# Moving the shared expert's down projection and an in projection to other places between the units of a selective-scan stage

**Trace summary.** One profiled execution on the slowest core, in us unless ns is written; L12 is line 12 of the kernel. 1 busy time (PEld: TensorE's weight loads), 2 busy tenths in 40 slices (PEclk: granted clock), 3 DMA queues, 4 the chain that ended last, 5 costly groups with the idle time before them and its releaser, 6 DMA issues.

```text
span 1559.0 us, 13944 instructions
## 1 busy us (share of the span) xinstructions
PE 1263.5 (81%) x4244; PEld 701.1 (45%) x4244; DVE 1413.8 (91%) x1462; ACT 835.8 (54%) x1341; POOL 794.4 (51%) x413
## 2 busy tenths in 40 slices
PE   6785687799699868987869999889998889923888
PEld 2322232343244324442526666566665666612444
DVE  4999999999999999988896999999899999977894
ACT  5754747564765456534864765546655444423442
POOL 0465456545654553350464455655556655565642
PEclk7898899999989988998978999999999999975999
DMA  7354456535553543350465678666887877854531
GB/s 252 96 135 128 106 129 142 140 103 143 140 137 91 146 129 102 91 164 23 94 177 186 237 257 259 234 249 234 268 244 234 280 258 283 267 161 139 164 106 55
DMA packets 99835, 264.27 MB, mean 170 GB/s; under 512 B 10833, under 2 KB 11345, under 8 KB 93617
## 3 DMA queue, kind: packets, MB, share of 16 engines
q1 hardware_dynamic: 87936, 225.36, 49.4%
q0 software_dynamic: 11440, 37.50, 7.2%
q10 hardware_dynamic: 384, 0.52, 0.1%
HBM read 233.73 MB, written 29.62 MB: 169 GB/s over the span
## 4 chain that ended last, share of the span: by engine, by line
DVE 42%; PE 24%; issue 9%; DMA 6%; POOL 5%; ACT 2%; DVEq 0%; SPq 0%; ACTq 0%; POOLq 0%
DVE state L1615 18%; DVE banks L1607 12%; PE banks L1108 8%; PE banks L1119 3%; DMA expert_w<-in_moe_w 3%; PE banks L1018 3%; POOL state L448 2%; DMA ys_d<-expert_out 2%; DVE y_scan L1626 2%; PE banks L1261 2%; PE banks L1067 1%; PE banks L1075 1%; PE banks L1087 1%; DVE du L1331 1%; DVE small L1385 1%
## 5 line engine op out<-in xcount | busy, mean ns | idle before, releaser
L448 POOL TENSOR_TENSOR state<-state,bc_rows 128x1024 f32<-128x1024 f32 x256 | 606.6, 2371 | 659.3 <-DVE banks L1607 659.2
L1018 PE MATMUL banks<-state,ident 128*128 128x512 f32 x640 | 338.1, 660 | 118.2 <-POOL state L448 118.2
L1615 DVE TENSOR_TENSOR_SCAN state<-decay,banks 128x1024 f32<-128x1024 f32 x176 | 402.1, 2285 | 7.0 <-ACT decay L673 1.7
L1607 DVE TENSOR_TENSOR banks<-du,bc_rows 128x1024 f32<-128x1024 f32 x256 | 315.2, 1231 | 12.8 <-issue 0.5
L1108 PE MATMUL banks<-z_gate,expert_w 128*128 128x256 f32 (+1 forms) x1504 | 287.1, 349 | 6.4 <-DMA expert_w<-in_moe_w 5.7
L1108 PEld LDWEIGHTS banks<-z_gate,expert_w 128*128 128x128 f32 x1504 | 251.5, 192 | 61.2 <-issue 21.3
L1018 PEld LDWEIGHTS banks<-state,ident 128*128 128x128 f32 x640 | 121.3, 204 | 307.9 <-POOL state L448 194.4
L673 ACT ACTIVATE decay<-delta,neg_a 128x511 f32<-128x511 f32 x352 | 230.7, 712 | 53.9 <-DVE state L1615 45.9
L1615 DVE TENSOR_TENSOR_SCAN state<-expert_w,banks 128x1024 f32<-128x1024 f32 x80 | 182.9, 2286 | 6.8 <-ACT expert_w L673 4.2
L1119 PE MATMUL banks<-expert_w,hidden 128*128 128x512 f32 x316 | 156.9, 612 | 2.9 <-DVE hidden L1636 2.9
L1626 DVE TENSOR_TENSOR y_scan<-y_scan,state 128x1024 f32<-128x1024 f32 x96 | 118.4, 1234 | 3.3 <-POOL state L448 3.3
(11 more groups left out here) (303 smaller groups left out, 1590.5 us busy)
## 6 DMA issues: line engine op xcount, KB each, us to landing
bc_rows<-bc_d SPq DMA_DIRECT2D x208, 512.0 KB, 5.0
expert_w<-in_moe_w SPq DMA_DIRECT2D x48, 1536.0 KB, 9.0
ys_d<-expert_out SPq DMA_DIRECT2D x32, 512.0 KB, 10.2
ctx_t<-in_ctxT SPq DMA_DIRECT2D x8, 512.0 KB, 6.8
x_res<-in_x SPq DMA_DIRECT2D x4, 1024.0 KB, 10.7
xn_d<-y_scan SPq DMA_DIRECT2D x4, 1024.0 KB, 7.4
ys_d<-expert_out SPq DMA_DIRECT2D x15, 256.0 KB, 9.5
out_x<-x_res SPq DMA_DIRECT2D x3, 1024.0 KB, 5.6
```

The costliest lines, as they stand in the source:

```text
L448: nc.gpsimd.tensor_tensor(W[:, c % 4], W[:, c % 4], bcast2(BC[:, u, 1, :]), ALU.mult).then_inc(mulc_done, 1)
L1018: mm = nc.tensor.matmul(PS[:, m], ID[:, :], W[:, c % 4, m, :], start=False, stop=True, skip_group_check=True)
L1607: nc.vector.tensor_tensor(drive(s), DU[:, s % 2, 2 * h:2 * h + 2, :], bcast2(BC[:, u, 0, :]), ALU.mult).then_inc(mulb_done, 1)
L1615: nc.vector.tensor_tensor_scan(flat(W[:, c % 4]), flat(DAS[c % da_slots(s, i)]), flat(drive(s)), 0.0, ALU.mult, ALU.add).then_inc(scan_don ...
```

**Starting point.**

| what | value |
|---|---|
| median of 3 runs | 1559.55 us (1554.24 to 1560.78) |
| profiled execution | 1560.78 us, span 1559.0 us |
| busy share of the span | VectorE (DVE) 91%, TensorE (PE) 81%, ScalarE 54%, GpSimd 51% |
| mean granted TensorE clock | 0.922 |
| `mul_b` (L1607) | mean 1231 ns |
| scan (L1615) | mean 2285 ns |
| gate, two instructions (L1402, L1403) | mean 1198 and 1214 ns |
| one `scan_add` (L1409) | mean 733 ns |
| one `shared_add` (L1650) | mean 741 ns |
| `stats`, four statistics (L1385) | mean 678 ns each |
| stage 3, turn 0: first `mul_b` | starts at 467.55 us |
| stage 3, turn 1: first `mul_b` | starts at 507.59 us |

**Computes.**

```python
# scan of one layer, ctx is the context
x = in_proj(ctx); u = silu(causal_conv4(x) + conv_b)
dt_lo, B, C = split(x_proj(u)); delta = softplus(dt_proj(dt_lo) + dt_proj_b)
for t in range(512):                      # 512 channels x 16 states
    state = state * exp(delta[t] * A) + (delta[t] * u[t]) * B[t]
    y[t] = sum_n(state * C[t])
y = (y + D * u) * silu(z)                 # z is layernorm(x)
# layer 0, feed-forward part
x = x + tanh(g_xattn[0]) * scan0(ctx, layernorm(x))
h = layernorm(x)
w, sel = route(h)                         # 4 of 16 experts
shared = silu(h @ shared_gate.T) * (h @ shared_up.T) @ shared_down.T
x = x + tanh(g_ffn[0]) * (experts(h, w, sel) + shared)
# layer 1: a scan again, then a dense part with low-rank experts
```

**Change tried.** On TensorE, in turn 0 of stages 1 to 4, the second half of the in projection comes ahead of the first sum instead of behind the second; where there is a shared expert to finish (stages 2 to 4), the first half of its down projection comes ahead of it too, and the second half moves from the start of turn 1 to behind the sixth sum of turn 0. The transposes and the last two convolutions move by one unit. On VectorE the gate moves from behind unit 2 to behind unit 3, `shared_hidden` from 3 to 2, and the shared additions from behind unit 7, and unit 2 of turn 1, to behind units 3 and 7.

```diff
--- before.py
+++ after.py
@@ -1134,36 +1134,34 @@
                 if f >= 0:
                     conv(p, 0)
                     conv(p, 1)
+                if g >= 0:
+                    shared_out(g, (0, 1))
                 if f >= 0:
+                    in_proj(p, 1)
                     pe.wait_ge(yg_done, f + 1)
                 sum_skip(s, 0)
                 for c in range(HPT):
                     sum_state(s, 0, c)
                     if f < 0 and c in (1, 2):
                         conv(p, c - 1)
-                    if c == 0 and f >= 0:
+                    if c == 1 and f >= 0:
                         if g >= 0:
-
-                            pe.wait_ge(shh_ready, IT * (g + 1))
+                            pe.wait_ge(shacc, QT * g + 2)
                         y_transposes(f, Y[:, yslot(f)], (0, 1))
-                    if c == 1 and f >= 0:
-                        in_proj(p, 1)
+                    if c == 2 and f >= 0:
                         y_transposes(f, Y[:, yslot(f)], (2, 3))
-                    if c == 3 and g >= 0:
-                        pe.wait_ge(xacc, QT * (f + 1))
-                        shared_out(g, (0, 1))
                     if c == 3 and f < 0:
                         in_proj(p, 1)
-                    if f >= 0 and c in (4, 5) or f < 0 and c in (5, 6):
-                        conv(p, c - (2 if f >= 0 else 3))
+                    if f >= 0 and c in (3, 4) or f < 0 and c in (5, 6):
+                        conv(p, c - (1 if f >= 0 else 3))
+                    if c == 5 and g >= 0:
+                        pe.wait_ge(xacc, QT * (f + 1))
+                        shared_out(g, (2, 3))
                 if s == NB:
                     break
                 for i in range(1, TURNS - 1):
                     for c in range(HPT):
                         sum_state(s, i, c)
-                        if i == 1 and c == 0 and g >= 0:
-                            pe.wait_ge(shacc, QT * g + 2)
-                            shared_out(g, (2, 3))
                         if i == 1 and c == 1:
                             x_proj(p)
                         if i == 1 and c in (4, 7):
@@ -1186,9 +1184,6 @@
             s, f, p = NB, NB - 1, NB + 1
             for c in range(HPT):
                 sum_state(s, 1, c)
-                if c == 0:
-                    pe.wait_ge(shacc, QT * (f - 1) + 2)
-                    shared_out(f - 1, (2, 3))
                 if c == 1:
                     pe.wait_ge(shacc, QT * f)
                     norm_transposes(f, XN, (0, 1))
@@ -1681,10 +1676,13 @@
                         first_sum(1)
                     if c == 1:
                         delta_u(s, 1)
-                    if c == 2 and f >= 0:
-                        dve.wait_ge(w_free, HS * s + PRE_W)
-                        gate_halves(f)
-                    if c == 3 and g >= 0:
+                    if c == 3:
+                        if f >= 0:
+                            dve.wait_ge(w_free, HS * s + PRE_W)
+                            gate_halves(f)
+                        if 0 <= g:
+                            shared_add(g, (0, 1))
+                    if c == 2 and g >= 0:
                         shared_hidden(g, 1)
                     if c == 4 and f >= 0:
                         scan_add(f, (0, 1), 0)
@@ -1692,15 +1690,13 @@
                         scan_add(f, (2, 3), 0)
                         dve.wait_ge(xacc, QT * (f + 1))
                         stats(f)
-                    if c == 7 and g >= 0:
-                        shared_add(g, (0, 1))
+                if g >= 0:
+                    shared_add(g, (2, 3))
                 if s == NB:
                     break
                 for i in range(1, TURNS - 1):
                     for c in range(HPT):
                         unit(s, i, c)
-                        if i == 1 and c == 2 and g >= 0:
-                            shared_add(g, (2, 3))
                         if i == 2 and c in (6, 7):
                             step_round(p, c - 6)
                 if f >= 0:
@@ -1729,8 +1725,6 @@
             norm_bias(2 * f + 1)
             for c in range(HPT):
                 unit(s, 1, c)
-                if c == 2:
-                    shared_add(f - 1, (2, 3))
             route(f, s, flat(SM[:, :, :]), T1, T2)
             shared_hidden(f, 0)
             slots()
```

**After the run.** The kernel now needs 0.7% more time.

The changed kernel takes 1570.81 us (median of 6 runs), the kernel before 1560.64 us in the same runs: a ratio of 1.007, with a 95% interval of 1.0047 to 1.0095. The profiled execution has a span of 1568.1 us. VectorE's busy time is 1415.7 us (1413.8 before) and TensorE's 1262.5 us (1263.5 before), so no work came or went.

A forecast was written before the change was run, and what follows sets the result against it. The prediction took VectorE to bound the five scan stages; waits of 4.5 + 2.2 + 2.2 + 1.8 + 3 x 2 us, less 3.7 us given back, made 13 us more. It forecast 1572 us, range 1560 to 1583 us.

The forecast's parts named there:

- new waits come at the fifth scan of each stage: Stages' fifth scan on VectorE: it overwrites a state buffer TensorE must first have summed, so it waits for that sum.
- what matters is how much TensorE work stands ahead of the first sum: Stages' first state sum: the change puts two 3.60 us projection halves ahead of it on TensorE, 7.1 us inserted in stage 3.
- Stage 3 was forecast at 4.5 us: Stage 3, fifth scan: TensorE already late, first sum ends at about 493.7, VectorE there at 489.2, waiting some 4.5 us.
- For stages 2 and 4 it said 2.2 us: Stages 2 and 4: estimated waits of 2.2 us; in stage 2 TensorE had 2.4 us idle before the skip sum.
- Stage 1 was forecast to wait 1.8 us more: Stage 1: gate comes one unit later and nothing covers the two sums behind it, about 1.8 us more wait.
- a wait of 2 us a stage for the second down projection: End of turn 0, stages 2 to 4: TensorE needs about 21.3 us from the first sum, VectorE 18.9; wait near 2 us.
- 3.7 us given back from the old waits of the shared additions: Shared additions: their waits in the kernel before, 3.7 us over these stages, vanish.
- The sum of 13 us: Whole kernel, time added: 4.5 + 2.2 + 2.2 + 1.8 + 3 x 2 - 3.7 = 13 us.
- The strongest way to the other side: TensorE catches up as the projection overlaps VectorE's work; no new wait, only 3.7 us vanish: 1556 us; no chance of its own.

**Why the prediction was right in its size and only in part in its cause.**

The main cause of the slowdown is the gate on VectorE, which stands one unit later. TensorE's skip sum and first state sum wait for it, and the fifth scan, which overwrites the first state buffer, waits for them; the multiply and scan of one unit (3.5 us), which used to run behind the gate, now run ahead of it and no longer cover the sums. The second cause, in stages 2 to 4, is the TensorE work put ahead of the sums: there the in projection ends 1.3, 2.0 and 1.3 us behind the gate.

Three measurements size the two. Stage 1 with only its gate put back takes 141.3 us instead of 145.2, and its wait falls from 4.6 to 0.7 us: there the gate is the whole loss. In stages 2 to 4 the waits are 8.4 us; with the in projection out from ahead of the sums, and the second down projection back in turn 1, 4.3 us of them stay, all behind the gate. By this reckoning some 8.1 of the 12.2 us of added waits are the gate's and 4.1 the in projection's. And in the kernel before, the gate's move (with the second shared hidden product, 1.3 us of cover, moved ahead of the gate as in the change) made the fifth scan wait 20.5 us in stages 1 to 4 instead of 0.8 and gave a ratio of 1.0125, 2.4 us of the wait in stage 2 being the half clock that followed the longer idle time; while the in projection ahead of the sums, alone, gave 3.1 us of such waits, 2.5 of them in stage 3, and a ratio of 0.9988. The parts do not add up: the whole change has 13.0 us of waits and a ratio of 1.007, less than the gate's move alone, since the projections fill TensorE's idle time ahead of the gate (the skip sum of stage 2 takes 1.88 us there, and 3.78 us at half clock with the gate's move alone), and the first shared addition, moved behind the gate, covers 1.4 us.

Not shown is what the gate put back in stages 2 to 4, with all else left, would give: as the projection ends last there, it should by these times free nothing, so the gate's share in those stages shows only once the projection is out of the way. Open too is what the first down projection ahead of the sums costs by itself; it was not tried alone.

- The prediction said that VectorE bounds these stages, that no work is added, and that new waits come at the fifth scan of each stage, for TensorE's first sum. Right: its waits went from 0.8 to 13.0 us, and VectorE's busy time from 1413.8 to 1415.7 us.
- It said that what matters is how much TensorE work stands ahead of the first sum, and reckoned with the gate's later place in stage 1 only. This step failed in part. TensorE's work does end last in stages 2 to 4 of the changed kernel, but not by much. With the in projection taken out from ahead of the sums in stages 2 to 4 the kernel took 1579.83 us (ratio 1.0129), not less than the changed kernel's 1570.81 (1.007): the waits of the fifth scan stayed at 3.1, 1.4 and 3.1 us, TensorE idled 2.0 us until the gate came in stages 2 and 4 and then ran its sums at a lower clock, and the second pair of additions waited 13.6 us instead of 3.7. With the second down projection out of turn 0 too, the fifth scan still waited 1.4 us in each of the three stages. Of the waits of 2.6, 3.3 and 2.6 us those 1.4 us a stage belong to the gate, and 1.2, 1.8 and 1.2 us to the in projection.
- Stage 3 was forecast at 4.5 us and measured at 3.3. The order of the chain was right (convolutions, down projection, in projection, skip sum, first sum without a gap), but TensorE was less late than in the kernel before: its convolutions end 14.3 us after the stage's first multiply (486.5 against 472.2), 15.5 us before (483.1 against 467.6). For stages 2 and 4 it said 2.2 us; 2.6 were measured.
- Stage 1 was forecast to wait 1.8 us more and waits 3.8 us more (4.6 against 0.8). The mechanism was right, the gate one unit later with little to cover the two sums: with the gate of stage 1 put back the stage takes 141.3 us instead of 145.2, while the in projection stays ahead. The term was mis-sized, it seems because the two sums were reckoned at full clock: 1.98 and 1.88 us, less the multiply (1.23) and the wait of before (0.8), give the 1.8. The kernel before already showed the skip sum of that stage at 3.71 us behind 6.91 us of idle; with the gate later it took 3.78, at a granted clock of 0.50 in the stretch that followed 7.0 us without a matmul. The Trainium skill (TensorE: Matmul & The Clock Gate, Part 1: The HAM clock gate) says that the throttled clock is the default and that activity releases it. This trace agrees, with 0.50 behind the idle time and 1.00 from the first state sum on.
- At the end of turn 0 it forecast a wait of 2 us a stage for the second down projection, and 3.7 us given back from the old waits of the shared additions. Given back they were, but the new waits are 1.2 us a stage, 3.7 in all, so the two terms cancel, where the forecast had 2.3 us left. The two additions run one behind the other: the first waits 0.28 us for its half of the projection, the second 0.96 us for the other, and the 0.75 us between them is work.
- Not foreseen: in stage 4 a wait of 1.7 us for ScalarE's decay is gone, so that stage gets only 1.2 us longer although its fifth scan waits 2.6 us.

The sum of 13 us stands against 10.8 us in the four stages and 10.2 us in the medians (1570.81 less 1560.64). With the measured terms it is 3.3 + 2.6 + 2.6 + 3.8 + 3.7 - 3.7 = 12.3 us, less 1.7 for the decay. That the forecast came so near is in part luck: a term too small by 2.0 us in stage 1 met terms too large by 1.2 us in stage 3 and by 2.3 us at the end of turn 0. The strongest way to the other side, no new wait and 3.7 us less, did not come.

**What to carry to other kernels.**

When an engine waits for another at a point in program order, ask first when the awaited result comes, and only then what work stands ahead: work put into time in which the engine idles anyway cost nothing in three stages of four (2.5 us of wait in the one where the engine was late already, ratio 0.9988 in all), and the same work behind the awaited result did cost (the second pair of additions waited 4.5 us a stage instead of 1.2). A producer moved one unit later (3.5 us) on the engine that sets the pace takes that time from the cover of everything behind it. When two things end within 1 to 2 us of each other ahead of a wait, as gate and in projection here, taking one away shows only the other. Before crediting a move with a wait that it removes, look at which chain ends at the wait: the additions' 1.2 us came back in full in another place.

**What the hardware showed that was not expected.**

The idle time that a later gate makes on TensorE costs twice. With 7.2 us of idle, the next 512-column sums ran at a granted clock of 0.50, and the skip sum took 3.78 us instead of 1.98; with 3.5 us of idle in stage 1 it still took 3.64 us. With 2.0 us of idle it took 1.98 us in one kernel, and 2.87 and 3.59 us in stages 2 and 4 of another; in stage 2 of the two kernels the mean granted clock over the two sums was 1.00 and 0.70. In the kernel before, 2.4 us of idle were followed by a skip sum of 1.98 us in stage 2 and of 3.47 us in stage 4. So an idle time of the same length does not always lower the clock.
